# Block numbers of a graph walk: 15 register loads a batch as 4 packed words, unpacked by shifts and masks

## The chip, the core and the metric

The kernel runs on one core of one Trainium2 chip. The metric is the device time of one execution in microseconds. Five engines run side by side, each with an instruction queue and a sequencer of its own: TensorE (PE in the profile, its weight loads PEld), VectorE (DVE), ScalarE (ACT), GpSimd (POOL) and SyncE (SP). A q behind an engine's name stands for its sequencer, the part that computes addresses in registers, waits on semaphores and hands instructions to the engine.

## The reference

Four graph layers, one after the other, on the same graph of 6,250 nodes (256 numbers each) and 106,250 edges sorted by target node:

```
x = layernorm(x + attention(x, edges; W, att_src, att_dst) + bias)           # 4 heads of 64
x = layernorm(x + perceptron block(x + sum over edges of x[src]))
h = relu(attention(x, edges; W1, ...)); x = layernorm(x + attention(h, edges; W2, ...))
x = layernorm(x + sum over edges of weight * (x @ W[type])[src])             # 16 types
```

An attention layer projects each node, scores each edge by leaky_relu(a_src[src] + a_dst[dst]), takes a softmax over the edges of one target, and sums the weighted rows of the sources into the target.

## The kernel before

The nodes lie in 49 blocks of 128, the edges in 831 tiles of 128. Since the edges are sorted by target, one walk passes through all pairs of an edge tile and a node block that share an edge: 879 steps. They are taken in 59 batches of K = 15 (the last has 9). Five stages make the walk, each with its own set of buffers: a0, a2 and a3 are attention (`aggregate_attention`), a1 and a4 plain sums (`aggregate`). Between them lie dense stages that the change does not touch.

In a walk GpSimd gathers the 128 source rows of each step by an indirect DMA (line 714 in attention, 1056 in a plain sum) into one of three slots of 15 steps; a slot is free again when TensorE has summed the batch three before. VectorE makes a one-hot matrix of each step's targets (line 830; 1080 or 1084), four steps ahead. TensorE multiplies it with the gathered rows (785; 1069), and VectorE adds the 128 sums in PSUM to the node block that the step belongs to (849, step 0 of a batch in four pieces at 858; 1100). Each add waits for the one before (`added`), as two steps can have the same block.

Which block a step belongs to is only known at run time. `lay_out_walk` computes it once, for all 885 places, as a row of 32-bit integers in one partition of SBUF (`g.block_of`, line 299), and the address of `g.sums` in the add is computed from a register. So at the start of each batch VectorE loads 15 registers with one instruction (line 685 by `blocks_of` in attention, called at 984; 1089 in the plain sums), and TensorE does the same (752) in attention, where it needs the block to pick the node scores of each step (758).

In attention a batch also carries the softmax of the next one, cut into pieces between the adds. Its order is written by hand (`HEADS_AT`, `TAILS_AT`): VectorE turns the places into a transposed one-hot (871, in a0 alone; a2 and a3 read it back by DMA), TensorE then computes 15 small products, the node scores (758, after step 2), VectorE reduces them (876, after step 2), and joins them with the rows (881); TensorE transposes the result (767, after step 4), VectorE scans it (887, with step 3 or 4), and so on until ScalarE takes the exponents (813) and weighs the gathered rows (818) for TensorE. The loop body on VectorE and TensorE holds three batches.

The address of an add, as it stands in the code:

```python
dve.wait_ge(summed, s + (FREE + 1))
if k:
    dve.wait_ge(added, s + OHS)
    acc = flat(g.sums[:, bass.ds(blk, 1), :])
    dve.tensor_tensor(acc, acc, p_sum[:, k % OHS, 0:ROW], ALU.add)\
        .then_inc(added, 1)
```

Register operations are built where an address or a wait needs them, so those of `blk` stand behind the wait for `added`.

Of the kernel before, what the change touches and what calls it, by code (L numbers as in the profile page):

```python
# [17 lines left out]
FP32 = mybir.dt.float32  # L18
BF16 = mybir.dt.bfloat16
I32 = mybir.dt.int32  # L20
U32 = mybir.dt.uint32
ALU = mybir.AluOpType
ACT = mybir.ActivationFunctionType
AX = mybir.AxisListType
ENG = mybir.EngineType
# [5 lines left out]
BLOCKS = -(-NODES // P)  # L31
# [5 lines left out]
K = 15  # L37
BATCHES = -(-STEPS // K)
STEPP = BATCHES * K
# [12 lines left out]
NOWHERE = 1 << 20  # L52
LN_EPS = 1e-5
SLOPE = 0.2
SKIP = "block numbers are counts of 48 comparisons, so 0..48"


def flat(ap):

    return ap.rearrange("p a b -> p (a b)")  # L60
# [40 lines left out]

def lay_out_walk(nc, sem, g, src, dst, etype, weight):


# [4 lines left out]
    with Memory(nc) as sb:  # L111
# [21 lines left out]
        rowf = room[:, 7 * CPAD:7 * CPAD + CHUNKS * W].rearrange("p (c e) -> p c e", c=CHUNKS)  # L133
        mrow = sb.sb("w_mrow", [P, CHUNKS, P + 1], FP32)
        dlb = sb.sb("w_dlb", [P, CHUNKS, P], BF16)
        small = sb.sb("w_small", [P, 3, CHUNKS], FP32)
        diags = sb.sb("w_diags", [P, 2, P], FP32)
        along = sb.sb("w_along", [P, 2, STEPP], FP32)
# [3 lines left out]
        p_brow = sb.ps("w_p_brow", [1, 1024])  # L142
# [7 lines left out]
        with nc.Block() as block:  # L150
# [129 lines left out]
            def _(dve):  # L280
                w = Own(own)
# [6 lines left out]
                for n, a in enumerate(range(0, TILES, 512)):  # L288
# [7 lines left out]
                    .then_inc(starts, 1)  # L296
                dve.wait_ge(bdone, 1)
                w.step(dve, dve.tensor_copy(bcol[:, :], p_bcol[:, 0:2 * CHUNKS]))
                w.step(dve, dve.tensor_copy(g.block_of[0:1, :], p_brow[0:1, 0:STEPP]))
                b = bcol[:, :].rearrange("p (c l) -> p c l", l=2)  # L300

                w.step(dve, dve.tensor_tensor(tid_f[:, :], sid[:, :], b[:, :, 1], ALU.subtract))
# [22 lines left out]
                                                     in1=srcs, op0=ALU.mult, op1=ALU.add))  # L325
# [283 lines left out]
def aggregate_attention(nc, sem, g, tag, first=False):  # L609
# [12 lines left out]
    with Memory(nc) as sb:  # L622
# [57 lines left out]
            i, b = i + (b + 1) // SLOTS, (b + 1) % SLOTS  # L680
            return i * SLOTS + b, i, b

        def blocks_of(q, engine):

            _, vals = nc.values_load_multi_w_load_instructions(
                g.block_of[0:1, bass.ds(q * K, K)], engines=[engine], min_val=0,
                max_val=BLOCKS - 1, skip_runtime_bounds_check_because=SKIP)
            return vals

        def slot(b):  # L690
            return G[:, b, :, :].rearrange("p k (h r) -> p k h r", h=HEADS)

# [8 lines left out]
        with nc.Block() as block:  # L701
# [46 lines left out]
            @block.tensor  # L748
            def _(pe):
                def node_scores(q):  # L750

                    blk = blocks_of(q, ENG.PE)
                    if first:
                        pe.wait_ge(t01_ok, q + 2)
                    else:
                        pe.wait_ge(t01_in, q * 16 + 16)
                    for k in range(K):
                        last = nc.tensor.matmul(  # L758
                            p_node[:, k * 6 * HEADS:(k + 1) * 6 * HEADS],
                            turned01[:, k * P:(k + 1) * P],  # L760
                            g.scores[:, bass.ds(blk[k], 1), :, :].rearrange("p a t h -> p (a t h)"),
                            start=True, stop=True)
                    last.then_inc(node_ok, 1)

                def turn_scores(q):
                    pe.wait_ge(sm_ok, q + 1)
                    nc.tensor.transpose(p_seg[:, 0:P], sm[:, :], g.ident[:, :])\
                        .then_inc(pseg_ok, 1)

                def turn_tops(q):  # L770


                    pe.wait_ge(diag_ok, q + 2)
                    nc.tensor.matmul(p_top[:, KH:3 * KH], g.ones[:, :], flat(diag[:, :, :]),
                                     start=True, stop=True)
                    nc.tensor.transpose(p_top[:, 0:KH], seg[:, :], g.ident[0:KH, 0:KH])\
                        .then_inc(top_ok, 1)

                def sum_up(q, b, k):
                    pe.wait_ge(onehot_ok, q * K + k + 1)  # L780
                    pe.wait_ge(weighted, q * K + k + 1)
                    if k == 0:
                        pe.wait_ge(extra_ok, q + 1)
                    pe.wait_ge(added, q * K + k + 1)
                    nc.tensor.matmul(p_sum[:, k % OHS, 0:ROW], onehot[:, k % OHS, :], G[:, b, k, :],  # L785
                                     start=True, stop=True).then_inc(summed, 1)

                def maxima(q):
                    node_scores(q)
                    turn_scores(q)  # L790
                    turn_tops(q)

                def turn(q, i, b, last=False):

                    for k in range(filled(q)):
                        sum_up(q, b, k)
                        if k in PRODUCTS and not last:
                            PRODUCTS[k](q + 1)


                PRODUCTS = {2: node_scores, 4: turn_scores, 6: turn_tops}
                maxima(0)
                with pe.Fori(0, LOOPS) as i:
                    for b in range(SLOTS):
                        turn(i * SLOTS + b, i, b)
                for b in range(PEELED):
                    turn(LOOPS * SLOTS + b, LOOPS, b, last=b == PEELED - 1)
# [17 lines left out]
            def _(dve):  # L825
# [154 lines left out]
                def turn(q, i, b, last=False):  # L980


                    w = Own(own, q * NCH + PRE)
                    blk = blocks_of(q, ENG.DVE)
                    n, j, m = after(i, b)
                    for k in range(filled(q)):
                        if not last or k + AHEAD < LASTK:
                            make_onehot(q, k + AHEAD)
                        if k == 0:
                            read_scale(q, w)  # L990
                        if not last:
                            maxima(2 * k, n, j, m, w)
                        add(q, k, blk[k], w)
                        if not last:
                            maxima(2 * k + 1, n, j, m, w)
                    assert w.n == NCH or last, w.n
# [4 lines left out]
                w = Own(own)  # L1001
# [21 lines left out]
def aggregate(nc, sem, g, tag, table, rows, weights):  # L1023

    OHS = RING
    with Memory(nc) as sb:
# [19 lines left out]
        with nc.Block() as block:  # L1046
# [28 lines left out]
            def _(dve):  # L1075
# [10 lines left out]
                                          ALU.is_equal, ALU.mult).then_inc(onehot_ok, 1)  # L1086

                def turn(q, i, b, last=False):
                    _, blk = nc.values_load_multi_w_load_instructions(
                        g.block_of[0:1, bass.ds(q * K, K)], engines=[ENG.DVE], min_val=0,  # L1090
                        max_val=BLOCKS - 1, skip_runtime_bounds_check_because=SKIP)
                    for k in range(filled(q)):
                        if not last or k + AHEAD < LASTK:
                            make_onehot(q, k + AHEAD)
                        s = q * K + k
                        dve.wait_ge(summed, s + (FREE + 1))

                        dve.wait_ge(added, s + OHS)
                        acc = flat(g.sums[:, bass.ds(blk[k], 1), 0:DIM])
                        dve.tensor_tensor(acc, acc, p_sum[:, k % OHS, 0:DIM], ALU.add)\  # L1100
                            .then_inc(added, 1)
# [552 lines left out]
class Kept:  # L1654


    def __init__(self, nc, sb, attention):
# [4 lines left out]
        self.rel_rows = sb.sb("rel_rows", [P, STEPP], U32)  # L1662
        self.place = sb.sb("place", [P, STEPP], FP32)
        self.edge_w = sb.sb("edge_w", [P, STEPP], FP32)
        self.block_of = sb.sb("block_of", [1, STEPP], I32)
        self.iota_f = sb.sb("iota_f", [P, P], FP32)
        self.iota_p = sb.sb("iota_p", [P, 1], FP32)
        self.ident = sb.sb("ident", [P, P], FP32)
# [92 lines left out]
```

## Time and profile before

| | us |
|---|---|
| median of 3 runs | 7560.4 |
| lowest, highest | 7558.8, 7566.8 |
| the profiled execution | 7568.9 |
| its span in the trace | 7567.1 |
| stage a0 (attention, first) | 229 to 1500 |
| stage a1 (plain sum) | 1668 to 2781 |
| stage a2 (attention) | 3044 to 4243 |
| stage a3 (attention) | 4430 to 5653 |
| stage a4 (plain sum) | 6380 to 7500 |

Four fifths of the span are the five walks. Times in the rows are counted from the start of the span. Register instructions are not counted as busy: an engine that waits for its own sequencer shows as idle, with "issue" as the reason. Registers are loaded by TENSOR_LOAD; ALU_OP is one register operation, FUSED_REGOPS several multiplications and additions in one instruction.

### The profile page before, as it was taken

The numbers are of one execution on the slowest core, as the hardware profiler recorded it, in microseconds if no ns is written. First come the engines' busy times: TensorE is split into PE (matmuls) and PEld (weight loads), VectorE is DVE, ScalarE is ACT, GpSimd is POOL, SyncE is SP. The second block draws the span as 40 slices with busy tenths as digits, with TensorE's granted clock in tenths as the row PEclk, the third lists the DMA queues.
The fourth block names the chain that finished last, engine by engine and source line by source line (L and its number), as shares of the span: only waits on it lengthen the run. The fifth ranks groups of instructions, "written<-read, shape, count | busy, mean of one in ns | idle before, by whom it ended". The sixth has DMA issues, their size and how long they took to land. (4 is left out here: it accounts for less than half of the span.)

```text
span 7567.1 us, 108191 instructions
## 1 busy us (share of the span) xinstructions
PE 4676.3 (62%) x17068; PEld 3360.1 (44%) x17069; DVE 4400.4 (58%) x15255; ACT 3077.4 (41%) x11915; POOL 4211.6 (56%) x4426
## 2 busy tenths in 40 slices
PE   4566666604444457677777557777769997444443
PEld 2344444403333346344444334444438886333332
DVE  2577777774444447677777657777772111545546
ACT  1566666600000004577777447777763332000000
POOL 0566666517777740667777247677740002777774
PEclk9777777757677778677777667777779998676776
DMA  4545554423333321444444344444444444333333
GB/s 110 149 139 143 145 142 141 126 89 105 105 105 105 104 76 65 128 126 128 129 128 130 104 128 127 126 131 127 127 116 160 164 169 143 105 104 105 105 104 94
DMA packets 446604, 918.31 MB, mean 121 GB/s; under 512 B 83769, under 2 KB 270406, under 8 KB 446182
## 3 DMA queue, kind: packets, MB, share of 16 engines
q0 software_dynamic: 211632, 594.38, 28.6%
q1 hardware_dynamic: 234565, 320.40, 12.9%
q14 instruction: 383, 3.13, 0.1%
q8 instruction: 24, 0.39, 0.0%
HBM read 721.94 MB, written 168.54 MB: 118 GB/s over the span
## 5 line engine op out<-in xcount | busy, mean ns | idle before, releaser
L714 POOL DMA_INDIRECT sb_a_rows<-gat_rows,sb_src_rows x2637 | 2524.4, 957 | 1757.5 <-issue 1237.3
L818 ACT ACTIVATE sb_a_rows<-sb_a_rows,sb_a_ex 128x65 f32<-128x65 f32 x10548 | 2546.4, 335 | 5.7
L785 PE MATMUL ps_a_psum<-sb_a_rows,sb_a_onehot 128*128 128x268 f32 x5274 | 2071.3, 540 | 454.2 <-DVE sb_a_onehot L830 281.4
L1069 PE MATMUL ps_a_psum<-sb_a_rows,sb_a_onehot 128*128 128x256 f32 x3516 | 1076.8, 476 | 1304.4 <-DMA sb_a_rows<-node_rows,sb_src_rows 724.4
L785 PEld LDWEIGHTS ps_a_psum<-sb_a_rows,sb_a_onehot 128*128 128x128 f32 x5274 | 1247.5, 259 | 1027.3 <-DVE sb_a_onehot L830 618.8
L1069 PEld LDWEIGHTS ps_a_psum<-sb_a_rows,sb_a_onehot 128*128 128x128 f32 x3516 | 829.1, 245 | 1552.5 <-issue 1323.2
L1056 POOL DMA_INDIRECT sb_a_rows<-relation_rows,sb_rel_rows x879 | 836.2, 951 | 1034.6 <-ACTq L1046 766.9
L1100 DVE TENSOR_TENSOR sb_sums<-sb_sums,ps_a_psum 128x256 f32 x1758 | 736.3, 419 | 767.0 <-PE ps_a_psum L1069 747.1
L830 DVE TENSOR_SCALAR sb_a_onehot<-sb_iota_f,sb_place 128x128 f32<-128x128 f32 x2637 | 766.8, 291 | 690.7 <-issue 611.4
L849 DVE TENSOR_TENSOR sb_sums<-sb_sums,ps_a_psum 128x268 f32 x2460 | 1060.5, 431 | 64.4 <-PE ps_a_psum L785 27.6
L1056 POOL DMA_INDIRECT sb_a_rows<-node_rows,sb_src_rows x879 | 834.5, 949 | 455.5 <-issue 267.6
L758 PE MATMUL ps_a_pnode<-sb_scores,sb_a_turned 128*128 x2655 | 350.7, 194 | 584.1 <-DVE sb_a_turned L871 295.0
L1235 PE MATMUL ps_rel_py<-sb_rel_w,sb_rel_xt 128*128 128x256 f32 x3136 | 685.7, 379 | 0.0
L1235 PEld LDWEIGHTS ps_rel_py<-sb_rel_w,sb_rel_xt 128*128 128x128 f32 x3136 | 592.9, 190 | 78.8
L758 PEld LDWEIGHTS ps_a_pnode<-sb_scores,sb_a_turned 128*128 128x128 bf16 x2655 | 268.3, 101 | 737.6 <-issue 671.5
L813 ACT ACTIVATE sb_a_ex<-sb_a_alpha 128x124 f32<-128x124 f32 x177 | 54.3, 307 | 1100.1 <-DVE sb_a_alpha L959 1100.1
L1535 ACT ACTIVATE sb_mlp_zt<-ps_mlp_pt 128x256 f32<-128x256 f32 x49 | 18.1, 380 | 1157.2 <-PE ps_mlp_pt L1491 1156.8
L1154 ACT ACTIVATE sb_end_std<-sb_end_std 128x7 f32<-128x7 f32 x7 | 1.5, 208 | 1181.4 <-DVE sb_end_std L1141 1181.4
L1257 ACT ACTIVATE sb_rel_out<-ps_rel_py 128x512 f32<-128x512 f32 x392 | 234.1, 597 | 440.7 <-PE ps_rel_py L1235 440.7
L1084 DVE TENSOR_SCALAR sb_a_onehot<-sb_iota_f,sb_place,sb_edge_w 128x128 f32<-128x128 f32 x879 | 310.6, 354 | 174.7 <-issue 171.6
L1080 DVE TENSOR_SCALAR sb_a_onehot<-sb_iota_f,sb_place 128x128 f32<-128x128 f32 x879 | 267.3, 305 | 175.4 <-issue 172.2
L1409 DVE TENSOR_TENSOR sb_f_t<-sb_f_own_rows,sb_f_self_w 128x1792 f32<-128x1792 f32 x21 | 42.5, 2026 | 422.9 <-DMA sb_f_own_rows<-gat_rows 421.9
(193 smaller groups left out, 3413.8 us busy)
## 6 DMA issues: line engine op xcount, KB each, us to landing
relation_rows<-sb_rel_out SPq DMA_DIRECT2D x98, 1024.0 KB, 4.4
sb_a_turned<-edge_to_node SPq DMA_DIRECT2D x118, 480.0 KB
sb_a_rows<-gat_rows,sb_src_rows POOLq DMA_INDIRECT x2637
sb_a_places<-places_in_block SPq DMA_DIRECT2D x59, 480.0 KB
edge_to_node<-sb_a_turned SPq DMA_DIRECT2D x59, 480.0 KB
gat_rows<-sb_p_rows SPq DMA_DIRECT2D x21, 938.0 KB, 4.4
sb_f_own_rows<-gat_rows SPq DMA_DIRECT2D x21, 938.0 KB
sb_a_rows<-node_rows,sb_src_rows POOLq DMA_INDIRECT x879
```

The lines of the kernel that those rows point to most:

```text
L714: pool.indirect_dma_start(out=G[:, q % SLOTS, k, :], out_offset=None, in_=g.table, in_offset=bass.IndirectOffsetOnAxis(ap=g.rows[:, q * K ...
L758: last = nc.tensor.matmul(p_node[:, k * 6 * HEADS:(k + 1) * 6 * HEADS], turned01[:, k * P:(k + 1) * P], g.scores[:, bass.ds(blk[k], 1), :, ...
L785: nc.tensor.matmul(p_sum[:, k % OHS, 0:ROW], onehot[:, k % OHS, :], G[:, b, k, :], start=True, stop=True).then_inc(summed, 1)
L818: last = act.activation(part, part, ACT.Copy, scale=ex[:, b, k * HEADS + h:k * HEADS + h + 1])
L830: dve.tensor_scalar(onehot[:, k % OHS, :], g.iota_f[:, :], g.place[:, bass.ds(s, 1)], None, ALU.is_equal)\
L849: dve.tensor_tensor(acc, acc, p_sum[:, k % OHS, 0:ROW], ALU.add)\
L1056: pool.indirect_dma_start(out=G[:, q % SLOTS, k, :], out_offset=None, in_=table, in_offset=bass.IndirectOffsetOnAxis(ap=rows[:, q * K + k: ...
L1069: nc.tensor.matmul(p_sum[:, k % OHS, 0:DIM], onehot[:, k % OHS, :], G[:, b, k, :], start=True, stop=True).then_inc(summed, 1)
L1080: dve.tensor_scalar(onehot[:, k % OHS, :], g.iota_f[:, :], g.place[:, bass.ds(s, 1)], None, ALU.is_equal)\
L1084: dve.tensor_scalar(onehot[:, k % OHS, :], g.iota_f[:, :], g.place[:, bass.ds(s, 1)], weights[:, bass.ds(s, 1)], ALU.is_equal, ALU.mult).t ...
L1100: dve.tensor_tensor(acc, acc, p_sum[:, k % OHS, 0:DIM], ALU.add)\
L1235: last = self.nc.tensor.matmul(self.p_y[:, n % self.BANKS, r * DIM:(r + 1) * DIM], self.xT[:, self.BUF[k], f * P:(f + 1) * P], self.w3[:, ...
```

## The change

Block numbers are at most 48 and fit in 6 bits. `lay_out_walk` now packs four steps' numbers into one word (by multiplying with 64 and adding, in float, then one conversion), 4 words for a batch, with the last word holding three. The 15 places become 16 bytes per batch. A new function `walk_blocks` replaces the three places that loaded the 15 registers: it loads 4, and gives each step's number as an expression, a shift and a mask of one word.

```diff
+FIELD_BITS = 6
+FIELD = 1 << FIELD_BITS
+PER_WORD = 4
+WORDS = -(-K // PER_WORD)
+def walk_blocks(nc, g, q, engine):
+    _, words = nc.values_load_multi_w_load_instructions(
+        g.block_of[0:1, bass.ds(q * WORDS, WORDS)], engines=[engine], min_val=0,
+        max_val=FIELD ** PER_WORD - 1, skip_runtime_bounds_check_because=SKIP)
+    return [nc.s_assert_within((words[k // PER_WORD] >> (FIELD_BITS * (k % PER_WORD))) & (FIELD - 1),
+                               0, BLOCKS - 1, skip_runtime_bounds_check_because=SKIP)
+            for k in range(K)]
...
-                w.step(dve, dve.tensor_copy(g.block_of[0:1, :], p_brow[0:1, 0:STEPP]))
+                row = p_brow[0:1, 0:STEPP].rearrange("a (q k) -> a q k", k=K)
+                whole = K // PER_WORD
+                w.step(dve, dve.tensor_copy(words[:, :, 0:whole], row[:, :, PER_WORD - 1::PER_WORD]))
+                w.inc(dve.scalar_tensor_tensor(
+                    out=words[:, :, 0:whole], in0=words[:, :, 0:whole], scalar=float(FIELD),
+                    in1=row[:, :, PER_WORD - 2:whole * PER_WORD:PER_WORD], op0=ALU.mult,
+                    op1=ALU.add))
+                w.step(dve, dve.tensor_copy(words[:, :, whole], row[:, :, K - 1]))
+                for n in (1, 0):
+                    w.step(dve, dve.scalar_tensor_tensor(
+                        out=words[:, :, :], in0=words[:, :, :], scalar=float(FIELD),
+                        in1=row[:, :, n::PER_WORD], op0=ALU.mult, op1=ALU.add))
+                w.step(dve, dve.tensor_copy(g.block_of[0:1, :],
+                                            words[:, :, :].rearrange("a q n -> a (q n)")))
...
-                    blk = blocks_of(q, ENG.PE)
+                    blk = walk_blocks(nc, g, q, ENG.PE)
...
-                    blk = blocks_of(q, ENG.DVE)
+                    blk = walk_blocks(nc, g, q, ENG.DVE)
...
-                    _, blk = nc.values_load_multi_w_load_instructions(
-                        g.block_of[0:1, bass.ds(q * K, K)], engines=[ENG.DVE], min_val=0,
-                        max_val=BLOCKS - 1, skip_runtime_bounds_check_because=SKIP)
+                    blk = walk_blocks(nc, g, q, ENG.DVE)
...
-        self.block_of = sb.sb("block_of", [1, STEPP], I32)
+        self.block_of = sb.sb("block_of", [1, BATCHES * WORDS], I32)
```

The order of the engines' work stays; register operations come in between. VectorE, stage a0, step 1 of a batch, before: the one-hot of step 5 (830), two operations for wait values (845, 847), the fused address operation ("ISA" is FUSED_REGOPS), the add.

```order
L830 ISA [waits a0_summed]
L830 TENSOR_SCALAR sb_a_onehot<-sb_iota_f,sb_place 128x128
L845 REGISTER_ALU
L847 REGISTER_ALU [waits a0_summed]
L849 ISA [waits a0_added]
L849 TENSOR_TENSOR sb_sums<-sb_sums,ps_a_psum 128x268
```

After, the same place:

```order
L851 ISA [waits a0_summed]
L851 TENSOR_SCALAR sb_a_onehot<-sb_iota_f,sb_place 128x128
L866 REGISTER_ALU
L868 REGISTER_ALU [waits a0_summed]
L870 REGISTER_ALU [waits a0_added]
L870 REGISTER_ALU
L870 ISA
L870 TENSOR_TENSOR sb_sums<-sb_sums,ps_a_psum 128x268
```

Two register operations, the shift and the mask, stand between the wait for the add before and the fused address operation, which held that wait. A step whose number lies lowest in its word (0, 4, 8, 12) has the mask alone.

TensorE, stage a0, the start of the node scores, before. (Semaphore numbers are used again by later stages, and a row has the first name: w_tids is here the semaphore that VectorE raises when the transposed one-hot is ready.)

```order
L685 ISA
L685 TENSOR_LOAD sb_block_of
L754 REGISTER_ALU
L758 ISA [waits w_tids]
L758 MATMUL ps_a_pnode<-sb_scores,sb_a_turned 128x24
L758 ISA
L758 MATMUL ps_a_pnode<-sb_scores,sb_a_turned 128x24
```

After, the same place:

```order
L110 ISA
L110 TENSOR_LOAD sb_block_of
L775 REGISTER_ALU
L779 REGISTER_ALU [waits w_tids]
L779 ISA
L779 MATMUL ps_a_pnode<-sb_scores,sb_a_turned 128x24
L779 REGISTER_ALU x2
L779 ISA
L779 MATMUL ps_a_pnode<-sb_scores,sb_a_turned 128x24
```

Here too the register operations follow the wait, one or two ahead of each of the 15 products. A batch has 26 of them on TensorE (attention) and 26 on VectorE (all five walks). The loop body of VectorE grows from 466 to 544 instructions in a0 and from 281 to 359 in the plain sums, that of TensorE from 250 to 328 in a0.

The array in SBUF keeps its place, which is a multiple of 64 bytes. A batch's registers lay 60 bytes apart and now lie 16 bytes apart.

## Rows read from the trace of the kernel before

**Rows 1.** The page, part 1: busy us of each engine, share, instructions.

```profile
PE 4676.3 (62%) x17068; PEld 3360.1 (44%) x17069; DVE 4400.4 (58%) x15255; ACT 3077.4 (41%) x11915; POOL 4211.6 (56%) x4426
```

**Rows 2.** Waits: engine, tile, line waited for; us in total, times, longest.

```profile
DVE sb_a_onehot L830 <- issue: 611.4, 158, 7.1
...
POOL sb_a_rows L1056 <- issue: 535.3, 1756, 0.3
...
POOL sb_a_rows L714 <- PE ps_a_psum L785: 332.5, 153, 5.7
```

**Rows 3.** The page, part 5: the gathers of the attention stages, busy and mean ns.

```profile
L714 POOL DMA_INDIRECT sb_a_rows<-gat_rows,sb_src_rows x2637 | 2524.4, 957 | 1757.5 <-issue 1237.3
```

**Rows 4.** VectorE's register loads in stages a0, a2, a3, a1: min/median/max ns, first and last start.

```profile
L685 DVEq TENSOR_LOAD <-sb_block_of x58: 1545/3385/3407, 258.7 to 1490.4; - x58
...
L685 DVEq TENSOR_LOAD <-sb_block_of x58: 1542/3386/3405, 3072.0 to 4233.7; - x58
...
L685 DVEq TENSOR_LOAD <-sb_block_of x59: 1542/3386/3410, 4458.1 to 5642.7; - x59
...
L1089 DVEq TENSOR_LOAD <-sb_block_of x59: 1543/3386/3401, 1681.6 to 2771.9; - x59
```

**Rows 5.** VectorE's register loads of batches 4 and 5 of stage a2.

```profile
L685 DVEq TENSOR_LOAD <-sb_block_of x1: 1556/1556/1556, 3159.9 to 3159.9; - x1
...
L685 DVEq TENSOR_LOAD <-sb_block_of x1: 3401/3401/3401, 3179.6 to 3179.6; - x1
```

**Rows 6.** TensorE's register loads, same columns.

```profile
L685 PEldq TENSOR_LOAD <-sb_block_of x177: 1573/3569/4657, 228.3 to 5623.8; - x177
```

**Rows 7.** Timeline, VectorE, a0: start, length, line, tiles, count, [idle before].

```profile
804.31 0.29 DVE L830 TENSOR_SCALAR sb_a_onehot<-sb_iota_f,sb_place 128x128 f32<-128x128 f32 x1 [3.65 <-issue]
...
1100.34 0.17 DVE L969 SCALAR_TENSOR_TENSOR sb_a_rows<-sb_a_ex,sb_opens 128x4 f32<-128x4 f32 x1
1100.65 0.43 DVE L849 TENSOR_TENSOR sb_sums<-sb_sums,ps_a_psum 128x268 f32 x1
...
1101.23 0.43 DVE L849 TENSOR_TENSOR sb_sums<-sb_sums,ps_a_psum 128x268 f32 x1
...
1101.82 0.43 DVE L849 TENSOR_TENSOR sb_sums<-sb_sums,ps_a_psum 128x268 f32 x1
1109.29 0.37 DVE L830 TENSOR_SCALAR sb_a_onehot<-sb_iota_f,sb_place 128x128 f32<-128x128 f32 x1 [7.04 <-issue]
```

**Rows 8.** Timeline, a0, the same batch: from the one-hot row to the scan.

```profile
1109.62 0.72 DVE L871 TENSOR_SCALAR sb_a_turned<-sb_a_places,sb_iota_p 128x1920 bf16<-128x1920 bf16 x1
...
1110.49 2.01 PE L758 MATMUL ps_a_pnode<-sb_scores,sb_a_turned 128*128 x15 [8.30 <-DVE sb_a_turned L871]
...
1112.54 0.53 DVE L876 TENSOR_REDUCE sb_a_node_scores<-ps_a_pnode 128x120 f32<-128x360 f32 x1
...
1114.90 0.41 DVE L887 TENSOR_TENSOR_SCAN sb_a_fwd<-sb_a_marks,ps_a_pseg 60x128 f32<-60x128 f32 x1 [0.47 <-PE ps_a_pseg L767]
```

**Rows 9.** Timeline, a2: node scores on TensorE and VectorE beside them.

```profile
3531.03 1.96 PE L758 MATMUL ps_a_pnode<-sb_scores,sb_a_turned 128*128 x15 [3.09 <-issue]
...
3533.95 0.53 DVE L876 TENSOR_REDUCE sb_a_node_scores<-ps_a_pnode 128x120 f32<-128x360 f32 x1
```

**Rows 10.** Register operations by line: VectorE's, then TensorE's; duration in ns.

```profile
L847 DVEq ALU_OP  x2394: 40/40/40, 262.1 to 5623.8; - x200
...
L849 DVEq FUSED_REGOPS  x2460: 57/57/64, 262.6 to 5652.2; - x190
...
L780 PEldq ALU_OP  x2508: 32/32/32, 259.6 to 5620.6; - x193
...
L758 PEldq FUSED_REGOPS  x2655: 46/46/51, 243.0 to 5629.3; - x190
```

**Rows 11.** Timeline, the end of stage a1: TensorE's last tiles, VectorE's next one-hot.

```profile
2772.89 7.07 PE L1069 MATMUL ps_a_psum<-sb_a_rows,sb_a_onehot 128*128 128x256 f32 x18 [2.82 <-DMA sb_a_rows<-node_rows,sb_src_rows]
2775.32 0.29 DVE L1080 TENSOR_SCALAR sb_a_onehot<-sb_iota_f,sb_place 128x128 f32<-128x128 f32 x1 [3.04 <-PE ps_a_psum L1069]
```

More of the change, by code:

```diff
@@ L135, in lay_out_walk @@
         dlb = sb.sb("w_dlb", [P, CHUNKS, P], BF16)
+        words = sb.sb("w_words", [1, BATCHES, WORDS], FP32)
         small = sb.sb("w_small", [P, 3, CHUNKS], FP32)
@@ L681, in after @@
             return i * SLOTS + b, i, b
-        def blocks_of(q, engine):
-            _, vals = nc.values_load_multi_w_load_instructions(
-                g.block_of[0:1, bass.ds(q * K, K)], engines=[engine], min_val=0,
-                max_val=BLOCKS - 1, skip_runtime_bounds_check_because=SKIP)
-            return vals
         def slot(b):
@@ L1088, in turn @@
                 def turn(q, i, b, last=False):
-                    _, blk = nc.values_load_multi_w_load_instructions(
-                        g.block_of[0:1, bass.ds(q * K, K)], engines=[ENG.DVE], min_val=0,
-                        max_val=BLOCKS - 1, skip_runtime_bounds_check_because=SKIP)
+                    blk = walk_blocks(nc, g, q, ENG.DVE)
                     for k in range(filled(q)):
```

## The prediction

> **What bounds the kernel now.** I read the waits first, then the timeline of single batches. No engine is busy over 62% of the span [rows 1], so busy time settles nothing; in the five walks the question is who sets the pace of a batch. Two candidates. GpSimd issues a gather in 0.957 us plus 0.305 us of issue time (535.3 / 1756) [rows 2, 3]: 15 make 18.9 us. In the plain sums it waits for nothing else (1756 times, none over 0.3 us) [rows 2], and the batches follow each other every 18.80 us ((2771.9 - 1681.6) / 58) [rows 4]: a1 and a4 go at the pace of the gathers. In attention GpSimd waited for a slot that TensorE had not yet summed, 332.5 us in 153 times [rows 2]; less the usual 0.3 us each, 287 us. There a batch takes (1490.4 - 258.7) / 57 = 21.6 us in a0 and 20.4 us in a2 and a3 [rows 4], and what sets it is VectorE with its sequencer. It stood idle 611.4 us in 158 times at the first one-hot of a batch, with "issue" as the reason [rows 2]: 3.65 us in an ordinary batch, 7.04 us where the loop branches back, so the branch costs 3.4 us more [rows 7]. The 3.65 us are the register load.
>
> So the load is on the path in the three attention walks, 177 batches, and hidden in the two others. A gain ends at the gathers' pace: at most 287 us.
>
> **What the load costs, before and after.** The trace has two prices for the same 15 words: 3.39 us and 1.55 us [rows 4, 5]. The cheap ones are each fourth batch (0, 4, 8 ...), 15 in each walk, on both engines; a batch lies 60 bytes behind the last, so each fourth starts on a multiple of 16 bytes. Mean on VectorE: (44 x 3.39 + 15 x 1.55) / 59 = **2.92 us**. TensorE: 3.57 and 1.57 [rows 6]. After the change each batch's four words start on a multiple of 16, so the cheap kind applies and the slow one can't return. Four words aligned are not in the trace. Low bound: the aligned load in proportion, 1.55 x 4/15 = 0.41 us. High bound: nothing gained beyond alignment, 1.55 us. Between: if the slow load reads word by word and the aligned one 16 bytes at a time, the difference of 1.84 us is 9 to 11 accesses fewer (the three odd words one by one or together), 0.20 or 0.17 us each; the rest is 0.33 or 0.88 us, and one access on top gives 0.53 or 1.05 us. I take **0.70 us**. Gain: 2.22 us a batch on VectorE.
>
> The Trainium skill (Runtime: NRT & Kernel Launch, Instruction fetch mechanics) puts a register load at about 200 ns a register. The slow rows agree (226 ns), the aligned ones do not (103 ns). By that rule four registers take an estimated 0.8 us, and the sum below would be 17 us higher; by the floor of about 600 ns in DMA: Bandwidth & Descriptors (Latency and other measured facts) it would be 17 us lower.
>
> **What the shifts and masks cost on VectorE.** A batch has 26 more operations (11 shifts, 15 masks). An ALU_OP runs 40 ns [rows 10], but its slot is longer. From the start of line 969 to the add behind it pass 0.31 us, with two ALU_OPs and a fused one between (1100.34 to 1100.65); from an add's end to the next add with only the fused one, 0.16 us (1101.66 to 1101.82) [rows 7]. The two cost some 0.17 us: **0.087 us each**, 26 x 0.087 = 2.26 us. Are they hidden? The order shows shift and mask behind the wait for the add before. The pair one-hot and add takes 0.59 us, which is 0.43 us of add plus 0.16 us of wake-up and fused operation: this chain has no slack, and each operation put into it counts. The same holds where the sequencer had just started a waiting instruction (line 969). By position: steps 1, 2, 7, 9, 10, 11, 13 and 14 pay 0.174 us in full, steps 0, 8 and 12 (mask alone) 0.087 us, step 3 about 0.15; steps 4 and 5 pay 0.02 and 0.10, step 6 nothing, since short softmax instructions are queued ahead of them on the engine. Sum **1.92 us**, of which steps 0 to 3 are 0.59 us and the rest 1.33 us. If each cost only its own 40 ns, it would be 0.9 us.
>
> **What they cost on TensorE.** Its 15 products take 2.01 us [rows 8], 0.13 us each, with one fused operation of 46 ns in each [rows 10]: this is sequencer pace, not work. An ALU_OP of 32 ns [rows 10] takes a slot between its own length and that 0.13 us; I take 0.09 us, VectorE's, so the 26 cost **2.34 us** (0.8 to 3.4). They come after the wait for the one-hot, so none is done ahead.
>
> In **a0** this is on the path. One-hot 1109.62, end 1110.34; products from 1110.49; VectorE's reduction at 1112.54 as they end; two tile sums and a transpose on TensorE; the scan at 1114.90 has waited for that transpose [rows 8]. All of it moves back 2.34 us, and VectorE's own 0.59 us up to step 3 fall into this time. TensorE's faster load gives nothing, as it waited 8.30 us for the one-hot anyway [rows 8]. A batch of a0: -2.22 + 1.33 + 2.34 = +1.45 us, times 58 = **+84 us**.
>
> In **a2 and a3** the products start right behind TensorE's load (3531.03) and end at 3532.99; VectorE reduces at 3533.95 [rows 9]: 0.96 us of slack. TensorE's chain changes by -3.57 + 0.70 + 2.34 = -0.5 us and starts, by my estimate, 0.5 us later, because the tile ahead of the load waits for a one-hot that steps 9 to 12 push back (0.61 us): together 0. VectorE's way from its last add to the reduction changes by -3.39 + 0.70 + 0.43 us (steps 0 to 2), and steps 9 to 14 push its start back by 0.96 us: together -1.3 us. That is 0.35 us more than the slack, and I put 0.35 us of new wait into two batches of three (in the third the branch gives TensorE time): 0.23 us. A batch: -2.22 + 1.92 + 0.23 = -0.07 us, **-4 us** a walk.
>
> **The rest.** In the plain sums VectorE needs about 15 x (0.59 + 0.15) us for pairs, with load and branch 15 us, and the gathers take 18.8: hidden. At the end they are not: VectorE's last load ran into TensorE's last tiles (3.04 us idle at 2775.32) [rows 11]; the load gets shorter, the 24 adds of the last two batches longer by 3 us: +1 us each. The packing puts six short instructions on one partition in place of one, +1 us. Together **+3 us**.
>
> **Sum**: 84 - 4 - 4 + 3 = +79 us. On the profiled execution's 7568.9 us that is 7648; it lies 8.5 us above the median, so I forecast 7560.4 + 79 = **7640 us**, 1% slower. A difference under 0.2%, 15 us, can't be told from none.
>
> **Rivals.**
> - *The operations are hidden, the load's gain stays.* This needs VectorE's and TensorE's sequencers to run ahead of their engines at the adds. For it: steps 4 to 6. Against: the 0.16 us between adds, and the 0.13 us step on TensorE. Then the gain of 2.2 us a batch is cut short by the gathers, 287 us in all: 7273. With VectorE's part at its 0.9 us (0.6 behind step 3) and TensorE's at 0.8, a0 changes by -2.22 + 0.6 + 0.8 = -0.8 us and a2 and a3 by -1.3: -197 us, 7363. Decided where the exposed operations cost less than the load gives, 2.2 us.
> - *The load hardly shrinks.* If a load is mostly fixed cost, it stays at 1.55 us: +0.85 us x 58 x 3 = +148, 7787. It speaks for it that the part that can't be split, 0.33 to 0.88 us, rests on a guess of how words are read.
> - *The longer loop body costs fetches.* The branch costs 3.4 us with 466 instructions. If 544 made it two such stops, or TensorE's body of 328 began to have one: 57 x 3.4 = +194 us, 7833. Against: 466 are already too many for a branch to find its target ready, and it stops once.
> - *No difference.* The load near its low bound, 0.41 us (-50 us), and TensorE's slots nearer 0.07 us (-30 us): +79 - 80, 7560.
>
> **How the numbers follow.** Forecast as worked out, slower: 0.62. Load stays dear: 0.08. Fetches: 0.04. Both are slower too: 0.74. No difference: 0.11. Hidden operations, in part or whole: 0.15. The range takes the load's low bound and cheaper slots on TensorE, down to 7530, and most of the dear load, with dearer slots, up to 7750; what is left out is most of the hidden case and the two dear ones.
>
> **What would show it.** TENSOR_LOAD 0.5 to 1.05 us in every batch, with no fourth. One-hot and add without softmax between 0.76 us in place of 0.59, 0.67 at steps 4, 8 and 12. The 15 products of the node scores about 4.3 us in place of 2.0. a0 at 23.1 us a batch, a2 and a3 at 20.3. Wrong it is if the products stay under 3 us or the pair at 0.59.

## The result, and the profile after

The changed kernel takes **7613.7 us** (median of 4 runs, 7610.9 to 7614.6) against 7563.6 us of the kernel before on the same chip (4 runs, 7558.8 to 7567.8): 0.7% slower, ratio 1.0066 with a 95% interval of 1.0048 to 1.0083. The two spans, 7612.1 and 7567.1 us, differ by 45.0 us.

The page, part 1, of the changed kernel, as [rows 1] before:

```profile
PE 4895.8 (64%) x17068; PEld 3334.3 (44%) x17069; DVE 4572.7 (60%) x15260; ACT 3077.6 (40%) x11915; POOL 4206.6 (55%) x4426
```

VectorE is busy 172 us more with five more instructions, TensorE 220 us more with as many as before. Little of that is longer instructions: added up one by one, VectorE's records grow by 30 us (5285 to 5315) and TensorE's by 57 (7166 to 7224). Busy time counts records that overlap only once, and they overlap less than before. As before, busy time settles nothing.

The changed kernel's waits (engine, tile, line waited for; us in total, times, longest), as [rows 2]; lines 714, 830, 758, 849, 858 and 887 are now 735, 851, 779, 870, 879 and 908:

```profile
POOL sb_a_rows L735 <- PE ps_a_psum L806: 386.5, 149, 7.2
...
DVE sb_a_onehot L851 <- issue: 216.2, 110, 4.3
DVE sb_a_node_scores L897 <- PE ps_a_pnode L779: 203.4, 139, 4.7
...
DVE sb_sums L870 <- issue: 117.5, 551, 0.5
...
DVE sb_a_fwd L908 <- PE ps_a_pseg L788: 44.7, 121, 0.6
...
DVE sb_sums L879 <- PE ps_a_psum L806: 32.7, 18, 2.5
```

The same waits of the kernel before for the node scores and ahead of the adds:

```profile
DVE sb_a_node_scores L876 <- PE ps_a_pnode L758: 46.4, 62, 4.5
...
DVE sb_sums L849 <- issue: 7.6, 32, 0.4
```

The load's share is gone: VectorE idles 216 us instead of 611 at a batch's first one-hot, and what is left is mostly the branch. In its place VectorE waits 203 us for TensorE's node scores (46 before) and 118 us for its own sequencer ahead of the adds (8 before), and GpSimd waits 386 us for slots instead of 332. The gathers are held up more than before.

The register loads, on VectorE in the walks a0, a1, a2, a3, a4, then on TensorE (min/median/max ns, first and last start), as [rows 4, 6]; and below them a4 of the kernel before, which those groups lack:

```profile
L110 DVEq TENSOR_LOAD <-sb_block_of x59: 340/345/595, 259.5 to 1578.2; - x59
...
L110 DVEq TENSOR_LOAD <-sb_block_of x59: 339/345/351, 1747.2 to 2836.7; - x59
...
L110 DVEq TENSOR_LOAD <-sb_block_of x59: 339/346/358, 3134.5 to 4299.9; - x59
...
L110 DVEq TENSOR_LOAD <-sb_block_of x59: 341/346/355, 4503.3 to 5692.7; - x59
...
L110 DVEq TENSOR_LOAD <-sb_block_of x59: 341/344/352, 6442.1 to 7531.9; - x59
...
L110 PEldq TENSOR_LOAD <-sb_block_of x177: 328/332/515, 229.0 to 5673.2; - x177
```

```profile
L1089 DVEq TENSOR_LOAD <-sb_block_of x59: 1541/3386/3414, 6393.8 to 7485.8; - x59
```

A load takes **0.35 us** on VectorE and 0.33 on TensorE in every batch, with no fourth that differs. From first load to first load the walks give the balance of the change:

| | before | changed | difference |
|---|---|---|---|
| a0 to a1 | 1422.9 | 1487.7 | +64.8 |
| a1 to a2 | 1390.4 | 1387.3 | -3.1 |
| a2 to a3 | 1386.1 | 1368.8 | -17.3 |
| a3 to a4 | 1935.7 | 1938.8 | +3.1 |
| head and tail | | | -2.5 |

A batch of a0 lasts (1578.2 - 259.5) / 58 = 22.7 us, of a2 20.1 and of a3 20.5. a1 and a4 stay at 18.8, the gathers' pace.

Timeline of a0, changed kernel, VectorE and TensorE (start, length, line, tiles, count, [idle before]), as [rows 7, 8]:

```profile
1103.22 0.43 DVE L870 TENSOR_TENSOR sb_sums<-sb_sums,ps_a_psum 128x268 f32 x1 [0.22 <-issue]
...
1103.57 0.28 DVE L851 TENSOR_SCALAR sb_a_onehot<-sb_iota_f,sb_place 128x128 f32<-128x128 f32 x1
1103.95 0.43 DVE L870 TENSOR_TENSOR sb_sums<-sb_sums,ps_a_psum 128x268 f32 x1
...
1105.72 0.72 DVE L892 TENSOR_SCALAR sb_a_turned<-sb_a_places,sb_iota_p 128x1920 bf16<-128x1920 bf16 x1
...
1106.67 4.40 PE L779 MATMUL ps_a_pnode<-sb_scores,sb_a_turned 128*128 x15 [0.41 <-DVE sb_a_turned L892]
...
1111.11 0.53 DVE L897 TENSOR_REDUCE sb_a_node_scores<-ps_a_pnode 128x120 f32<-128x360 f32 x1 [2.44 <-PE ps_a_pnode L779]
...
1113.48 0.41 DVE L908 TENSOR_TENSOR_SCAN sb_a_fwd<-sb_a_marks,ps_a_pseg 60x128 f32<-60x128 f32 x1 [0.32 <-PE ps_a_pseg L788]
```

From add to add pass 0.73 us (1103.22 to 1103.95) where [rows 7] have 0.58. The 15 products run 4.40 us in place of 2.01, and VectorE's reduction has waited 2.44 us for them where it followed at once in [rows 8]. The scan ends its wait 7.76 us after the transposed one-hot began; before it was 5.28.

Timeline of a2, changed kernel, as [rows 9]:

```profile
3582.01 3.02 PE L806 MATMUL ps_a_psum<-sb_a_rows,sb_a_onehot 128*128 128x268 f32 x6 [1.42 <-DVE sb_a_rows L990]
...
3584.82 0.64 PE L779 MATMUL ps_a_pnode<-sb_scores,sb_a_turned 128*128 x7
...
3585.62 1.03 PE L779 MATMUL ps_a_pnode<-sb_scores,sb_a_turned 128*128 x4 [0.16 <-issue]
...
3586.82 1.03 PE L779 MATMUL ps_a_pnode<-sb_scores,sb_a_turned 128*128 x4 [0.17 <-issue]
...
3587.89 0.53 DVE L897 TENSOR_REDUCE sb_a_node_scores<-ps_a_pnode 128x120 f32<-128x360 f32 x1 [0.54 <-PE ps_a_pnode L779]
```

Here the first seven products were queued behind sums that still ran, so about half of the operations were done meanwhile. Still the reduction waits 0.54 us in this batch, where that of [rows 9] has 0.96 us of slack.

### The profile page after: what moved, and what is told of

It reads as the page before. It is cut to its first block and busy times, and to the rows that moved or that the text cites. A ratio compares the mean times of both kernels' runs of the same rounds, so it can differ in the third digit from the quotient of the medians.

```text
span 7612.1 us, 120413 instructions
## 1 busy us (share of the span) xinstructions
PE 4895.8 (64%) x17068; PEld 3334.3 (44%) x17069; DVE 4572.7 (60%) x15260; ACT 3077.6 (40%) x11915; POOL 4206.6 (55%) x4426
## 3 DMA queue, kind: packets, MB, share of 16 engines
q14 instruction: 441, 3.61, 0.2%
## 5 line engine op out<-in xcount | busy, mean ns | idle before, releaser
L806 PE MATMUL ps_a_psum<-sb_a_rows,sb_a_onehot 128*128 128x268 f32 x5274 | 2147.1, 555 | 507.4 <-DVE sb_a_onehot L851 297.5
L1090 PE MATMUL ps_a_psum<-sb_a_rows,sb_a_onehot 128*128 128x256 f32 x3516 | 1128.9, 476 | 1244.2 <-DMA sb_a_rows<-node_rows,sb_src_rows 684.6
L779 PE MATMUL ps_a_pnode<-sb_scores,sb_a_turned 128*128 x2655 | 463.9, 190 | 414.1 <-DVE sb_a_turned L892 146.9
```

The lines of the kernel that those rows point to most:

```text
L779: last = nc.tensor.matmul(p_node[:, k * 6 * HEADS:(k + 1) * 6 * HEADS], turned01[:, k * P:(k + 1) * P], g.scores[:, bass.ds(blk[k], 1), :, ...
L1090: nc.tensor.matmul(p_sum[:, k % OHS, 0:DIM], onehot[:, k % OHS, :], G[:, b, k, :], start=True, stop=True).then_inc(summed, 1)
```

## The experiments

Each time is compared with the kernel before, run beside it on the same chip; its median lay between 7557.1 and 7560.9 us. Lengths of walks are from VectorE's first load in one to its first load in the next.

### price: what a register load costs

A stretch ahead of the walks loads registers on VectorE, each form twice (one run, 7594.7 us):

```diff
+priced = pricing.sb("priced", [1, 64], I32)      # starts on a multiple of 16 bytes
+nc.values_load_multi_w_load_instructions(priced[0:1, off:off + n], engines=[ENG.DVE], ...)
```

> The kernel before, with 32 register loads on VectorE added behind the layout stage (each size twice, from zeroed SBUF), to price a load by words and alignment; nothing else changes. Known so far: 15 words, start a multiple of 16 bytes: 1.55 us; 15 words otherwise: 3.39 us; 4 words on a multiple of 16: 0.34 us. Theory A (whole pieces of 16 bytes cost about 0.30 us, odd words 0.22 us each): 16 words aligned 1.24 us, 12 words 0.94, 8 words 0.64, 3 words 0.7, 2 words 0.45, 5 words 0.56, 4 words off by one word 0.9. Theory B (pieces of 16 bytes whether full or not, 0.40 us for each after the first): 16 words 1.55 us, 12 words 1.15, 8 words 0.74, 5 words 0.74, 1 to 3 words 0.34. Theory C (the price goes by words alone, 0.09 us each when aligned): 16 words 1.64, 8 words 0.75, 1 word 0.1.

The loads of this kernel on VectorE, in this order: 1, 2, 3, 4, 8, 12, 15, 16 words from word 0, then 4, 15 and 16 words from word 1 (min/median/max ns, one instruction each):

```profile
L408 DVEq TENSOR_LOAD <-sb_priced x1: 315/315/315, 107.9 to 107.9; - x1
...
L409 DVEq TENSOR_LOAD <-sb_priced x1: 530/530/530, 108.5 to 108.5; - x1
...
L411 DVEq TENSOR_LOAD <-sb_priced x1: 743/743/743, 110.3 to 110.3; - x1
...
L413 DVEq TENSOR_LOAD <-sb_priced x1: 357/357/357, 112.5 to 112.5; - x1
...
L417 DVEq TENSOR_LOAD <-sb_priced x1: 596/596/596, 115.8 to 115.8; - x1
...
L419 DVEq TENSOR_LOAD <-sb_priced x1: 846/846/846, 117.7 to 117.7; - x1
...
L421 DVEq TENSOR_LOAD <-sb_priced x1: 1544/1544/1544, 120.1 to 120.1; - x1
...
L423 DVEq TENSOR_LOAD <-sb_priced x1: 1107/1107/1107, 123.9 to 123.9; - x1
...
L425 DVEq TENSOR_LOAD <-sb_priced x1: 975/975/975, 126.9 to 126.9; - x1
...
L429 DVEq TENSOR_LOAD <-sb_priced x1: 3384/3384/3384, 132.2 to 132.2; - x1
...
L433 DVEq TENSOR_LOAD <-sb_priced x1: 3606/3606/3606, 141.3 to 141.3; - x1
```

From a multiple of 16 bytes 4, 8, 12 and 16 words cost 0.36, 0.60, 0.85 and 1.11 us: **0.25 us for each 16 bytes on a base of 0.1**. Words that don't make up 16 bytes cost about 0.22 us each: 1, 2, 3 words 0.32, 0.53, 0.74, and 12 + 3 words 1.54. Off alignment every word goes alone: 4 cost 0.97, 15 cost 3.38, 16 cost 3.61. The second load of each form is within 0.02 us of the one shown. So three words are dearer than four, and fifteen dearer than sixteen, which rules out theories B and C of the expectation; A has the right form, with 0.25 us and not 0.30 for a whole piece. The 1.55 and 3.39 us of [rows 4, 5] are one form of load at two starts.

### aligned15 and aligned16: alignment without packing

```diff
-self.block_of = sb.sb("block_of", [1, STEPP], I32)
+self.block_of = sb.sb("block_of", [1, BATCHES * PITCH], I32)      # PITCH = 16
-g.block_of[0:1, bass.ds(q * K, K)]
+g.block_of[0:1, bass.ds(q * PITCH, K)]          # aligned15
+g.block_of[0:1, bass.ds(q * PITCH, PITCH)]      # aligned16
```

> The kernel before with each batch's 15 words 64 bytes apart in place of 60: all 15 registers are still loaded, no shift or mask anywhere. Theory 1 (VectorE's load is on the path of the attention walks): every load takes 1.55 us, mean gain (44 x 3.39 + 15 x 1.55) / 59 - 1.55 = 1.37 us a batch, a0, a2 and a3 each 80 us shorter: 7563 - 240 = 7325 us. Rival (the path runs through TensorE's node scores): a0 hardly gains, since the node scores wait for the one-hot and not for the load: 7563 - 160 or less, 7400. Rival (the price does not go by alignment but by which batch it is): no change, 7563.

> Each batch's 15 numbers start at a multiple of 16 words, no packing, and the load takes 16 words instead of 15, the sixteenth unused. By the prices measured alone the load falls from 1.54 to 1.10 us. Theory (whole pieces of 16 bytes are the cheap form, and a0 is still set by VectorE): a0 gains up to 0.44 x 58 = 26 us against the aligned load of 15 words, the other walks already go at the gathers' pace: about 7262 us, ratio 0.961. Rival (a load of 16 costs as much in the walk as one of 15, or the gathers bound a0 too by now): 7288 us, ratio 0.9645.

Measured: aligned15 **7288.0 us**, ratio 0.9647 (0.9631 to 0.9663); aligned16 **7260.7 us**, 0.9605 (0.9592 to 0.9618). aligned16's register loads (TensorE, VectorE in attention, VectorE in the plain sums) and GpSimd's wait for slots:

```profile
L689 PEldq TENSOR_LOAD <-sb_block_of x177: 1102/1107/1298, 229.3 to 5321.1; - x177
L689 DVEq TENSOR_LOAD <-sb_block_of x177: 1093/1103/1351, 259.8 to 5337.5; - x177
...
L1093 DVEq TENSOR_LOAD <-sb_block_of x118: 1096/1100/1118, 1554.7 to 7177.4; - x118
...
POOL sb_a_rows L718 <- PE ps_a_psum L789: 30.4, 56, 2.1
```

GpSimd waits 30 us for slots in place of 332. a2 and a3 are at the gathers' pace with either load (1297.4 and 1300.9 us for a2), so the second step of 0.44 us is worth something only in a0, which goes from 1326.5 to 1294.9, 31.6 us. The expectation of 26 us by 0.44 x 58 was 6 short, and aligned15 gained 37 us more than expected. Both beat the changed kernel: with no shift and no mask anywhere, a bare change of pitch gains 3.5%, and 4% if the load takes the unused sixteenth word too, where packing loses 0.7%.

### four_plain and ops_only: the two halves of the change

four_plain loads 4 aligned words and derives 15 numbers from them by additions. These are not the right block numbers, so its sums land in wrong blocks and only its time counts. The additions cost no instruction of their own: the trace has as many register operations as the kernel before (23,767 ALU_OP and FUSED_REGOPS on VectorE, 8258 on TensorE). ops_only keeps the 15 loads and adds the shifts and masks (each word is stored multiplied by 64 to the power k % 4).

```diff
+return [vals[k // 4] + k % 4 for k in range(K)]                     # four_plain
+return [(vals[k] >> (6 * (k % 4))) & 63 for k in range(K)]          # ops_only
```

> The load of the changed kernel without its shifts and masks: 4 aligned words a batch, steps 4n to 4n+3 use word n plus 0 to 3 as their block (so the sums go to wrong blocks; the amount of work is the same). Theory 1 (load on the path, shifts and masks what takes the gain away): load 0.34 us, 2.58 us less a batch than before; a0 falls from 21.6 to 19.0 us a batch, a2 and a3 to the gathers' 18.9: about -150 - 87 - 87 = -320, cut by the 287 us that GpSimd waited: 7280 us. Rival (VectorE's load is not what the walk waits for): above 7500.

> The shifts and masks of the changed kernel on the load of the kernel before: 15 words, 60 bytes apart, each number shifted up by 0, 6, 12 or 18 bits when it is stored, and taken apart as in the changed kernel. Theory 1 (they lie on the path behind the waits): on VectorE +1.9 us a batch, on TensorE the 15 products 4.4 us in place of 2.0; a0 +1.33 + 2.4 = +3.7 us a batch, +216 us; a2 and a3 +1.9 and up to 0.9 of new wait, +110 to +160 us each: 7563 + 436 to 536, 8000 to 8100 us. Rival (they are mostly hidden and the load simply gained little): under 7700 us.

Measured: four_plain **7236.3 us**, ratio 0.9577 (0.9561 to 0.9593); ops_only **8081.3 us**, 1.0694 (1.0676 to 1.0712). four_plain has every walk at the gathers' pace (a0 1272.0 us), 321 us below the kernel before, so the ceiling of 287 us in the prediction was 34 short. In ops_only a0 grows by 215.7 us, 3.72 us a batch; the prediction's 1.33 + 2.34 = 3.67. a2 and a3 grow by 146.8 and 148.7, some 2.5 us a batch, of which the prediction's 1.92 are VectorE's operations; the other 0.6 are new waits, within the "up to 0.9" of this run's expectation. (The prediction's 0.23 for them holds for the short load and can't be compared here.) The two halves together lose 524 us for the operations and gain the load's 2.58 us x 58 x 3 = 449 back: +75, near the measured +50.

### pe_alone and dve_alone: whose operations, whose load

Both sets of numbers are stored; one engine gets the packed words, the other loads its 15 as before.

```diff
+self.block_both = sb.sb("block_both", [33, STEPP], I32)     # row 0 plain, row 32 packed
 def walk_blocks(nc, g, q, engine):
+    if engine != ENG.PE:                                     # dve_alone: != ENG.DVE
+        return 15 plain loads from block_both[0:1]
```

> Only TensorE gets the packed words (loaded from a second row of numbers) with the shifts and masks; VectorE loads its 15 words as before. Theory (VectorE's load stood on the path and TensorE's beside it, so TensorE's part brings only its 26 operations): the 15 products take 4.4 us in place of 2.0, walk a0 grows by about 2.4 us a batch x 58 = +139 us, a2 and a3 by 0.6 to 1.2 us a batch = +35 to +70 each, together about 7790 us (7730 to 7830) against 7560 of the kernel before. Rival (TensorE's load was on the path as much as VectorE's): its shorter load pays for its operations, -2.58 + 2.4 = about 0, so 7550 to 7590.

> Only VectorE gets the packed words with the shifts and masks; TensorE loads its 15 words as before and makes its products in 2.0 us. Theory: a0 gains the load of 2.58 us and pays 1.33 to 1.92 us for operations, -0.66 to -1.25 us a batch x 58 = -38 to -72; a2 and a3 the same or less, -38 to -72 each; together about 7400 us (7340 to 7450). Rival (TensorE's load was on the path): what VectorE gains is waited for on TensorE, and its operations remain: 7560 to 7680.

Measured: pe_alone **7678.5 us**, ratio 1.0153 (1.0138 to 1.0169); dve_alone **7538.5 us**, 0.9971 (0.9960 to 0.9982).

| | a0 | a2 | a3 |
|---|---|---|---|
| before | 1422.9 | 1386.1 | 1935.7 |
| pe_alone | 1556.4 | 1386.0 | 1914.7 |
| dve_alone | 1375.2 | 1386.1 | 1955.1 |
| both (the changed kernel) | 1487.7 | 1368.8 | 1938.8 |

In a0 the theory holds: TensorE's packing costs 133.5 us (139 expected, with nothing for its own faster load), VectorE's packing gives 47.7 (38 to 72 expected). The two do not add up: they would make +85.8, and together they make +64.8. That is the side to expect if part of VectorE's operations falls into its wait for TensorE, as the prediction has it (0.59 us a batch, 34 us); how large that part is was not tried apart. VectorE's waits for the node scores over a0, of the kernel before and then of pe_alone:

```profile
DVE sb_a_node_scores L876 <- PE ps_a_pnode L758: 18.3, 40, 4.5
```

```profile
DVE sb_a_node_scores L903 <- PE ps_a_pnode L785: 165.3, 59, 4.7
```

147 us of new wait behind the same VectorE code. In a2 and a3 the theory fell twice. pe_alone does not cost 35 to 70 us there: TensorE's shorter load pays for its operations, as the rival had it, though only there. And dve_alone gains nothing in a2 and loses 19 us in a3. VectorE's waits over a2, of the kernel before and of dve_alone:

```profile
DVE sb_a_node_scores L876 <- PE ps_a_pnode L758: 12.9, 11, 4.0
...
DVE sb_a_fwd L887 <- PE ps_a_pseg L767: 7.4, 17, 0.6
...
DVE sb_sums L849 <- PE ps_a_psum L785: 3.3, 9, 0.4
```

```profile
DVE sb_a_node_scores L903 <- PE ps_a_pnode L785: 43.8, 30, 3.5
...
DVE sb_sums L876 <- PE ps_a_psum L812: 19.8, 65, 0.6
...
DVE sb_a_fwd L914 <- PE ps_a_pseg L794: 13.6, 33, 0.6
```

VectorE comes earlier, and waits for TensorE's node scores 30.9 us more, for its sums 16.5 more and before the scan 6.2 more. TensorE still spends up to 3.57 us on its load between sum 2 and the products. One batch of a2 in dve_alone's timeline:

```profile
3293.91 1.98 PE L785 MATMUL ps_a_pnode<-sb_scores,sb_a_turned 128*128 x15 [2.99 <-issue]
...
3295.93 0.53 DVE L903 TENSOR_REDUCE sb_a_node_scores<-ps_a_pnode 128x120 f32<-128x360 f32 x1 [1.26 <-PE ps_a_pnode L785]
```

TensorE stood idle for 2.99 us during its load, and VectorE for 1.26 us behind it. That it is this load which holds VectorE up can be read from each fourth batch: in the 14 turns of a2 in which TensorE's load is the cheap one (1.58 us in place of 3.57) VectorE does not wait for the node scores at all, in the other 44 it waits 1.0 us on average. So in a2 both engines' chains are nearly equally long, and shortening one of them moves the wait to the other. Why a3 does not do as a2, with 21 us less in pe_alone and 19 us more in dve_alone, is not shown.

### pe_ahead and early: the same operations in other places

Both are the changed kernel with its 26 operations an engine. In pe_ahead TensorE loads and unpacks ahead of the first sum of a batch and keeps 15 registers until after step 2. early has that too, and on VectorE each step's shift and mask ahead of the step's waits.

```diff
 # TensorE, one batch (pe_ahead and early)
+blk = [now(pe, words, k) for k in range(K)]     # load, shift, mask into own registers
 for k in range(filled(q)):
     sum_up(q, b, k)
-    if k == 2: node_scores(q + 1)               # loaded and unpacked here
+    if k == 2: node_scores(q + 1, blk)
 # VectorE, one step (early alone)
+blk = now(dve, words, k)
 dve.wait_ge(summed, s + (FREE + 1))
 dve.wait_ge(added, s + OHS)
```

> The same 26 shifts and masks on both engines as in the changed kernel, in other places: TensorE loads the 4 words and works out the 15 numbers ahead of the first sum of a batch, where it waits for VectorE and ScalarE anyway, and VectorE has each step's shift and mask ahead of that step's waits. Theory (what costs is where the operations stand): TensorE's 2.4 us go into its idle time at the batch's start, the products take 2.0 us again, and VectorE keeps what its own steady pace is made of: about 7375 us (7300 to 7440). Rival (each operation costs wherever it stands): as the changed kernel, about 7610 us.

> As the changed kernel, but TensorE alone loads and works out its 15 numbers ahead of the first sum of a batch; VectorE's shifts and masks stay behind its waits. Tells which half of the gain of `early` (7607 to 7301 us) is whose. Theory (TensorE's load and operations stood between sum 2 and the node scores, on the path of a0, a2 and a3): a0 loses 2.4 + 0.34 us a batch x 58 = -157 us, a2 and a3 about 45 each, so 7360 us (7320 to 7420). Rival (it was VectorE's operations behind its waits that cost): 7500 to 7600 us.

Measured: pe_ahead **7359.1 us**, ratio 0.9735 (0.9720 to 0.9750); early **7300.8 us**, 0.9658 (0.9643 to 0.9672). The 7607 us in the expectation is no time of these runs; the changed kernel takes 7613.7 us. pe_ahead's waits, VectorE for the scan and the node scores and GpSimd for slots:

```profile
DVE sb_a_fwd L935 <- PE ps_a_pseg L812: 14.3, 46, 0.6
...
DVE sb_a_node_scores L924 <- PE ps_a_pnode L803: 2.2, 1, 2.2
...
POOL sb_a_rows L756 <- PE ps_a_psum L830: 122.7, 68, 3.6
```

The wait for the node scores falls from 203 us to 2, and a0 by 152.5 us against the changed kernel (157 expected), a2 by 48.0, a3 by 51.6 (45 expected). One batch of its a2, TensorE alone:

```profile
3470.66 3.02 PE L830 MATMUL ps_a_psum<-sb_a_rows,sb_a_onehot 128*128 128x268 f32 x6 [2.66 <-ACT sb_a_rows L866]
3473.47 0.60 PE L803 MATMUL ps_a_pnode<-sb_scores,sb_a_turned 128*128 x15
```

In a0 this settles where the change lost: TensorE's operations stood behind the wait for the one-hot. Moved to a place where TensorE waits anyway, as many cost next to nothing. The load moved with them, but aligned16_ahead below shows that moving a load of 1.10 us changes nothing in a0. In a2 and a3 the gain has more than one source. The load is out of the way too, and the 15 products, right behind the sums, take 0.60 us, where they take 1.98 even in the kernel before (in a0 it is 1.66 for 2.00). How much of the 48 and 52 us belongs to the operations alone was not tried apart. early takes 58 us more: 9.8 in a0, and 20.0 and 31.0 in a2 and a3, which brings a2 to the gathers' pace and a3 within 10 us of it. So position matters on VectorE as well, but in a0 hardly; that the operations are part of its sequencer's own pace there is my reading and was not tried apart. early came out 74 us below what was expected for it.

### aligned16_ahead: the last of a0

aligned16 with TensorE's load ahead of the first sum, as in pe_ahead.

> The aligned load of 16 words, and TensorE's moved ahead of the first sum of a batch. Only a0 is still above the gathers' pace with the aligned load (1311 us against 1288 where the load is 0.35 us). Theory (TensorE's 1.10 us between sum 2 and the node scores are what is left on a0's path): a0 falls by the rest, 22 us, to 7239 us. Rival (a0 is held by VectorE's own instructions and load): 7261 us, no change from the aligned load of 16.

Measured: **7255.9 us**, ratio 0.9597 (0.9583 to 0.9610). The interval overlaps aligned16's, and a0 lasts 1294.8 us where aligned16 has 1294.9: the rival was right, and TensorE's load does not stand in a0's way. The 23 us down to four_plain's 1272.0 are then VectorE's, whose load there is 0.75 us shorter; that was not tried apart.

## Why the prediction came out as it did

It forecast 7640 us and 1% slower, with +79 us; the measured difference is +50. The direction and the mechanism of a0 held; one term of the sum was outside its bounds, and a second, the waits in a2 and a3, was too small, which pulled the other way. So luck has a part in the direction and in how near the forecast came: with the load's true size and nothing else changed, the sum would have been +79 - 62 = +17 us, hardly a difference.

- **What bounds the kernel.** Held for the plain sums, by the gathers, and for a0. For a2 and a3 the prediction named VectorE with its sequencer and gave TensorE 0.96 us of slack. dve_alone shows that TensorE's load is about as near the path there: VectorE's gain, 38 us a walk by the prediction's count of operations, came to nothing. The ceiling was 287 us by the waits at slots and measured 321.
- **The load, 0.70 us within 0.41 to 1.55.** This step failed. It took 0.345 us, below the low bound, which was the aligned load of 15 words in proportion. The price run shows why a proportion is no bound: of those 1.55 us 0.70 belong to the three odd words, which four aligned words do not have. The estimate by accesses had the right picture, 9 accesses fewer, but gave both kinds 0.20 us. With 0.25 for 16 bytes and 0.22 to 0.23 for a word the rest is 0.1 and not 0.33. Its size: (0.70 - 0.345) x 58 x 3 = 62 us too little gain.
- **VectorE's shifts and masks.** Held in size: the pair takes 0.73 us for the forecast 0.76, so an operation has 0.075 us and not 0.087.
- **TensorE's.** Held: 4.40 us for 15 products where about 4.3 stood, 0.092 us each for 0.09, and pe_alone and pe_ahead show it on the path of a0.
- **a0.** +1.45 us a batch was forecast, +84 us; it was +64.8. With the measured load the same sum is -2.58 + 1.33 + 2.34 = +1.09 x 58 = 63.
- **a2 and a3.** -4 us each was forecast; it was -17.3 and +3.1. With the measured load the sum is -2.58 + 1.92 + 0.23 = -0.43 x 58 = -25 each, so the term for new waits was too small: the measured lengths leave 0.36 us in a2 and 0.71 in a3. The wait for the node scores, which the term was about, is near its size: 15.7 us more in a2 (28.6 for 12.9) and 17.2 in a3 (32.4 for 15.2), 0.27 and 0.30 us a batch. What the sum lacks are waits of the adds for TensorE's sums: 18.5 us more in a2 and 12.0 in a3, and in a3 another 32 us ahead of step 0 (line 879) that the kernel before does not have, whose cause is not shown. The sum also took the dear loads, 3.57 and 3.39 us, for every batch of both chains, though each engine has the cheap one in every fourth. pe_ahead shows that TensorE was what VectorE waited for: with its load and operations out of the way the two walks gain 65.3 and 48.5 us against the kernel before.
- **The rest**, +3 us, was about -6.
- **The rivals.** "No difference" named the load near its low bound, and that part came true, but not the cheaper slots on TensorE. Hidden operations did not occur in this order; pe_ahead and early show what hiding brings, 7359 and 7301 us. No extra stop for fetches: the longest idle time at a first one-hot was 7.1 us and is 4.3, shorter by about what the load lost. The pause behind the loop's branch itself has a median of 3.15 us on VectorE before and 3.28 after (57 branches of the attention walks), and on TensorE of 0.06 us in both, so the branch costs what it did.

The Trainium skill (Runtime: NRT & Kernel Launch, Instruction fetch mechanics) has about 200 ns a register, on a page that speaks of loads from HBM. The loads here read SBUF; words that go alone are near the figure, 0.22 us, four aligned ones are not, 0.345 us together. The Trainium skill's floor of about 600 ns (DMA: Bandwidth & Descriptors, Latency and other measured facts) is not seen: one word takes 0.315 us and four take 0.357.

## What to carry to other kernels

Before packing data to load fewer registers, look at where each load starts: a pitch of 16 words with the last one unused took the load from 2.92 to 1.10 us and gained 4%, with no operation added. If numbers have to be worked out from registers, put that ahead of a wait that the engine has anyway; behind the wait each operation adds its 0.07 to 0.09 us to whoever waits for the engine. And where two engines share a chain, cost the change on both: the gain on one ends at what the other still needs.

## What the hardware showed that was not expected

- Three words cost 0.743 us and four 0.357; fifteen cost 1.54 and sixteen 1.11.
- One word off alignment, a load of 15 goes from 1.54 to 3.38 us and one of 4 from 0.36 to 0.97; by its price no part of it goes in larger pieces (15 x 0.22 us and the base of 0.1), though 12 of the 15 words lie in whole groups of 16 bytes.
- In pe_ahead TensorE holds fifteen numbers in registers across three sums, with no register operation more for it (9438 ALU_OP in place of 9495).
- The pause behind a loop's branch is 3.15 to 3.28 us on VectorE in the attention walks and 0.22 to 0.24 us in the plain sums, whose loop bodies are shorter, and 0.06 us on TensorE.
